# Three groups of DMAs for a position bias move from SyncE's instruction stream to ScalarE's, in a two-layer attention and feed-forward kernel on eight cores

## The chip, the cores and the metric

The kernel runs on the 8 cores of one Trainium2 chip. Each core computes one row of the batch on its own: no core waits for another. The metric is the device time in microseconds (us) of the slowest core. TensorE (PE) does the matrix products, VectorE (DVE), ScalarE (ACT) and GpSimd (POOL) the rest; SyncE (SP) issues DMAs. ScalarE can issue DMAs too, out of the same instruction stream as its arithmetic. The profile calls the two streams of transfers q1 (issued by SP) and q10 (issued by ACT). Both are carried by the same 16 DMA engines of the core.

## The reference, cut to what matters

```
x   = x + xattn0(layernorm(x), ctx, rel_bias)     # 16 heads, bias by relative position
x   = x + moe(layernorm(x))                       # 8 experts, the best one for each token
x   = x + xattn1(layernorm(x), ctx)               # 16 heads, no position bias
out = x + ffn(layernorm(x))                       # ternary weights, a low-rank side path

bias   = rel_bias[bucket(key - token)]            # [16 heads, 512 tokens, 64 keys], layer 0 only
scores = einsum('bhtd,bhsd->bhts', q, k) + bias
```

For a core, x is [512, 256] in f32 and ctx is [64, 256]. Beyond a certain distance every key falls into the last bucket of its side, so only the first 160 tokens (TB) have a bias that differs among the 64 keys.

## The kernel before, in words

The 512 tokens are cut into two chunks of 256: chunk 0 holds the later tokens, chunk 1 the earlier ones, which include the 160 with a bias. A piece of work has a name and a chunk (`q0/1`: the queries of layer 0 for chunk 1). The order of the pieces on every engine is written out by hand in the table PROGRAMS, one text for each engine, and each engine runs its list strictly in order; semaphores join the engines.

The part of the program that matters here is layer 0's attention:

- ACT: `k0` builds a table, `bl` copies the bias lines out of PSUM, `x0` copies transposed x, `es` and `et` take sums over the expert weights `ew_s` (L630), `q0/0` and `q0/1` round the queries to bf16 (L575), `st` takes sums over the two feed-forward weights (L669, L673), `t0` copies the maxima (L586), `we0` scales the first experts, `s0` takes exponentials (L595), and so on.
- PE: `m0/c` computes scores for the maxima of chunk c, `t0/c` transposes the maxima, `s0/c` computes the final scores (L1224, and L1229 for the bias), then `w0`, `v0` and `d0` the sums, `r0/c` spreads the inverses (L1288), `o0/c` is the output product.

The bias goes through HBM. PE forms a table of 48 bias lines (16 heads in three bf16 parts, 224 relative positions each), ACT copies it to the tile `lines`, and one DMA writes it to `ld` (bias_lines) in HBM. Two pairs of DMAs then read it back, sliding along a line: `bias_keys` (piece `bm`) fills `bmax` for the maxima, 128 x 16 and 32 x 16 pieces of 64 bf16 values (128 bytes); `bias_tokens` (piece `bt`) fills `bst` for the scores, twice 64 x 24 pieces of 160 bf16 values (320 bytes). `m0/1` on PE waits for `bmax_loaded`, and `s0/1` on PE for `bst_loaded`. Nothing else reads them.

In the kernel before, all this is issued by SP, among the loads of the weights: `lines_out` (`bl`), `bias_keys` and `bias_tokens` are steps of SP's list, and SP waits there for `lines_ready` and `lines_stored`. ACT issues two DMAs in all, the constants and the bias table at the very start. Each weight is loaded with one piece for each of 128 partitions: 16 KB long for the experts (`ew`), 8 KB for `wp` and `wfc`, 4 KB for `wvo` and `wkq`, 2 KB for `bvo`.

Of the kernel before, what the change touches and what calls it, by code (L numbers as in the profile page):

```python
# [27 lines left out]
P = 128  # L28
B, T, D = 8, 512, 256
S = 64  # L30
H, DH = 16, 16
# [7 lines left out]
NP = H // 2  # L39
# [4 lines left out]
TB = 160  # L44
NL = TB + S
# [48 lines left out]
for _name, _width in dict(rw=KT * E, rb=E, gate=1, bq=KT, bk=KT).items():  # L94
# [29 lines left out]

PROGRAMS = {
    "sp": """
        lx/0 lx/1 lq0/0 le/0 lk0/0 lc/0 ls/0 bl/0 lp/0 lf/0 bm/0 lv0/0 bt/0 lk1/0 lr/0 lv1/0 lb/0 ya/0 yb/0 ya/1 yb/1
    """,
    "pool": """
        n0a/0 n0a/1 kb0/0 eb/0 n1a/0 n1a/1 e0/0 e1/0 e0/1 e1/1 n2a/0 kb1/0 n2a/1 ub/0 n2b/0 n3a/0 n2b/1 n3a/1 c0/0 c1/0  # L130
        c2/0 c3/0 c0/1 c1/1 c2/1 yb/0 ya/0
    """,
    "act": """
        k0/0 bl/0 x0/0 x0/1 es/0 et/0 q0/0 q0/1 st/0 t0/0 we0/0 s0/0 we1/0 w0/0 t0/1 v0/0 we2/0 d0/0 s0/1 yf/0 w0/1 d0/1
        v0/1 x1/0 yw/0 we3/0 g/0 e0/0 x1/1 e1/0 h/0 yg/0 g/1 e0/1 e1/1 h/1 x2/0 tf/0 q1/0 x2/1 t1/0 q1/1 s1/0 yx/0 w1/0
        t1/1 v1/0 d1/0 s1/1 tu/0 w1/1 d1/1 v1/1 x3/0 tw/0 l/0 c0/0 x3/1 c1/0 l/1 c2/0 c3/0 c0/1 c1/1 c2/1 c3/1
    """,
# [17 lines left out]
def homes(name, c):  # L155
    return HOMES.get(f"{name}/{c}", HOMES.get(name, ()))


def turn(name, c, i=0):

    at = ORDERS["pe"].index((name, c))
    own = homes(name, c)
    return 1 + own[:i].count(own[i]) + sum(homes(n, k).count(own[i]) for n, k in ORDERS["pe"][:at])
# [7 lines left out]
def run(engine, pieces):  # L171

    assert {name for name, _ in ORDERS[engine]} == set(pieces), engine
    for name, c in ORDERS[engine]:
        pieces[name](c)
# [7 lines left out]
def first_tile(c):  # L183

    return (CH - 1 - c) * I


def cols(c):
    return slice(first_tile(c) * P, first_tile(c) * P + W)


def tiles(c):
    return slice(first_tile(c), first_tile(c) + I)
# [55 lines left out]
def xattn_ffn(nc, x, ctxT, wq0, wk0, wkq1, wvo, rel, ew, eb3r, bvo, wfc, wp, u, vfb, con, out):  # L249
    es = ExitStack()  # L250
    with es:
        def sb(name, shape, dt=F32):
            return es.enter_context(nc.sbuf_tensor(name, shape, dt))

        def sem(name):
            return es.enter_context(nc.semaphore(name))
# [44 lines left out]
        lines = sb("lines", [3 * H, NL], BF16)  # L301
        bmax = sb("bmax", [P, 2, H * S], BF16)
        bst = sb("bst", [P, 3, NP, TB], BF16)
# [44 lines left out]
        ld = nc.dram_tensor("bias_lines", (3 * H, NL), BF16, kind="Internal").ap()  # L348
# [10 lines left out]
        zeroed, sel_ready = sem("zeroed"), sem("sel_ready")  # L359
# [5 lines left out]
        relp_ready, lines_ready, lines_stored, bmax_loaded, bst_loaded = (  # L365
            sem(n) for n in ("relp_ready", "lines_ready", "lines_stored", "bmax_loaded", "bst_loaded"))
# [23 lines left out]
        def place(name, c, i=0):  # L390

            b_ = homes(name, c)[i]
            return Place(bank[b_], ready[b_], freed[b_], turn(name, c, i))
# [3 lines left out]
        @block.sync  # L397
        def _(sp):
            y_rows = out.rearrange("(t p) d -> p t d", p=P)

            def load(sem_, *pairs):

                def piece(c):
                    for dst, src in pairs:
                        sp.dma_start(dst, src).then_inc(sem_, 16)
                return piece

            def lines_out(c):
                sp.wait_ge(lines_ready, 1)
                sp.dma_start(ld, lines[:]).then_inc(lines_stored, 16)  # L410

            def bias_keys(c):

                sp.wait_ge(lines_stored, 16)
                sp.wait_ge(zeroed, 1)
                for tile, rows in enumerate((P, TB - P)):
                    src = bass.AP(ld.tensor, tile * P, [[1, rows], [NL, H], [1, S]])
                    sp.dma_start(bmax[0:rows, tile].rearrange("p (h s) -> p h s", h=H), src).then_inc(bmax_loaded, 16)

            def bias_tokens(c):  # L420

                sp.wait_ge(lines_stored, 16)
                for half in range(2):
                    src = bass.AP(ld.tensor, half * NL, [[1, S], [2 * NL, 3 * NP], [1, TB]])
                    sp.dma_start(bst[half * S:(half + 1) * S].rearrange("p a n t -> p (a n) t"), src).then_inc(bst_loaded, 16)

            def store(ii):
                def piece(c):
                    i = first_tile(c) + ii
                    sp.wait_ge(y_ready[ii][c], 1)  # L430
                    sp.dma_start(y_rows[:, i], y[:, i]).then_inc(stored, 16)
                return piece

            run("sp", dict(
                lx=lambda c: load(ld_x[c], (xs[0][:, tiles(c)], x[:, tiles(c)]))(c),
                lc=load(ld_ctx, (ctx_s[:], ctxT)), lq0=load(ld_wq0, (wq0_s[:], wq0)), lk0=load(ld_wk0, (wk0_s[:], wk0)),
                lk1=load(ld_wkq1, (wkq1_s[:], wkq1)),
                lv0=load(ld_wvo[0], (wvo_s[0][:], wvo[0])), lv1=load(ld_wvo[1], (wvo_s[1][:], wvo[1])),
                lr=load(ld_rt, (eb_s[:], eb3r)), le=load(ld_moe, (ew_s[:], ew)), lb=load(ld_b, (bvo_s[:], bvo)),
                lp=load(ld_wp, (wp_s[:], wp)), lf=load(ld_fc, (wfc_s[:], wfc)), ls=load(ld_side, (u_s[:], u), (vfb_s[:], vfb)),  # L440
                bl=lines_out, bm=bias_keys, bt=bias_tokens, ya=store(0), yb=store(1)))
            sp.wait_ge(stored, 16 * TT)

        @block.gpsimd
# [105 lines left out]
        def _(act):  # L550
# [19 lines left out]
            def rounded_q(l):  # L570
                def piece(c):
                    act.wait_ge(place(f"q{l}", c).ready, place(f"q{l}", c).turn)
                    src = place(f"q{l}", c).psum[:].rearrange("p (k t) -> p k t", k=KT)
                    if l == 0:
                        act.activation(qb[l][:, :, cols(c)], src, ACT.Copy).then_inc(qb_ready[l], 1)  # L575
                    else:
                        act.wait_ge(ld_con, 16)
                        for m in range(KT):
                            ins = act.activation(qb[l][:, m, cols(c)], src[:, m], ACT.Identity, bias=bq_s[:, m:m + 1])
                        ins.then_inc(qb_ready[l], 1)  # L580
                return piece

            def maxima(l):
                def piece(c):
                    act.wait_ge(place(f"t{l}", c).ready, place(f"t{l}", c).turn)
                    act.activation(mT[l][:, cols(c)], place(f"t{l}", c).psum[:].bitcast(BF16)[:, 0:W],  # L586
                                   ACT.Copy).then_inc(place(f"t{l}", c).freed, 1)
                return piece

            def probabilities(l):  # L590
                def piece(c):
                    for j in range(PJ):
                        at = place(f"s{l}", c, j)
                        act.wait_ge(at.ready, at.turn)
                        act.activation(prob[l][:].rearrange("p (m j) t -> p j m t", m=KT)[:, j, :, cols(c)],  # L595
                                       at.psum[:].rearrange("p (m t) -> p m t", m=KT),
                                       ACT.Exp, scale=SCALES[l]).then_inc(at.freed, 1)
                return piece
# [22 lines left out]
            def line_copy(c):  # L621
                act.wait_ge(place("bl", c).ready, place("bl", c).turn)
                act.activation(lines[:], place("bl", c).psum[0:3 * H, 0:NL], ACT.Copy).then_inc(lines_ready, 1)
                act.wait_ge(lines_ready, 1)
                act.sem_inc(place("bl", c).freed, 1)

            def expert_sums(k):
                def piece(c):
                    act.wait_ge(ld_moe, 16)
                    act.activation(ewl[:, k], ew_s[:, k], ACT.Abs, scale=SHIFT / SHIFT_E, accum_out=ews[:, k:k + 1]).then_inc(ew_sums, 1)  # L630
                    act.wait_ge(ew_sums, k + 1)
                return piece
# [73 lines left out]
            def hidden(j):  # L706
# [12 lines left out]
                return piece  # L719

            run("act", dict(
                k0=tables, bl=line_copy, q0=rounded_q(0), q1=rounded_q(1), t0=maxima(0), t1=maxima(1),
                s0=probabilities(0), s1=probabilities(1),
                v0=weighted_sums(0), v1=weighted_sums(1), w0=sums(0), w1=sums(1), d0=inverses(0), d1=inverses(1),
                es=expert_sums(0), et=expert_sums(1), **{f"we{ep}": high_experts(ep) for ep in range(4)},
                g=route, h=onehots, e0=gated(0), e1=gated(1),
                st=row_sums, yf=rounded(wfc_s, sfcr, fc_rounded, 0, FT // 2), yg=rounded(wfc_s, sfcr, fc_rounded, 1, FT // 2),
# [792 lines left out]
```

## Time and profile before

| | us |
|---|---|
| median of the 2 runs shown | 129.68 (128.72 and 130.65) |
| the profiled execution, its own time | 129.35 |
| span of its slowest core (core 4) | 127.6 |
| spans of the 8 cores | 124.2 to 127.6 |

| engine (core 4) | busy us | share |
|---|---|---|
| PE | 100.1 | 78% |
| DVE | 87.7 | 69% |
| ACT | 70.6 | 55% |
| POOL | 46.7 | 37% |

The time of a run lies a little over the span of its slowest core: here 129.35 beside 127.6. A row of a timeline gives the start in us from the first instruction, the duration, the engine, the line of the kernel, the operation and its tiles; in square brackets stands how long the engine had been idle before it and what released it. "SPq" and "ACTq" are DMA-issuing instructions of SP and ACT: their duration is the time for which they held their instruction stream, not that of the transfer. "To landing" is the time from the start of the issue until the data is there.

### The profile page before, as it was taken

What the parts mean: (1) busy time and instruction counts of PE and PEld (TensorE: products, weight loads), DVE (VectorE), ACT (ScalarE), POOL (GpSimd) and SP (SyncE); (2) the same over time, 40 slices, a digit from 0 to 9 for tenths busy, and PEclk for the clock granted to TensorE, in tenths of its full rate; (3) what the DMA queues carried; (4) which work ended last, traced back from release to release, by engine and by line L of the source; (5) the groups of instructions that cost most, each with busy time, mean ns of one, the idle gap of its engine ahead of it and who ended that gap; (6) DMA issues with size and microseconds to landing.
All of it is one profiled execution on the core that took longest, in us unless ns stands there. A gap on an engine that the chain in (4) does not pass through costs nothing. (4 is left out here: it accounts for less than half of the span.)

```text
span 127.6 us, 2242 instructions; the slowest of 8 cores (124.2 to 127.6 us)
## 1 busy us (share of the span) xinstructions
PE 100.1 (78%) x773; PEld 63.5 (50%) x773; DVE 87.7 (69%) x226; ACT 70.6 (55%) x144; POOL 46.7 (37%) x70
## 2 busy tenths in 40 slices
PE   0006986668729698999999899797989988898990
PEld 0004764224417564745443347464457676787860
DVE  1076028979480267896999999877788695299873
ACT  4012299997840665747946105607784475898600
POOL 8322006000006911027908780203930603579630
PEclk9999999999995999999999999999999999999998
DMA  2999898979894000000000000000000000000022
GB/s 30 192 359 303 273 335 292 110 191 124 156 258 158 3 0 5 0 0 0 0 0 0 5 0 0 5 0 0 5 0 0 5 0 0 5 0 0 0 82 82
DMA packets 8478, 9.50 MB, mean 75 GB/s; under 512 B 6124, under 2 KB 7060, under 8 KB 8084
## 3 DMA queue, kind: packets, MB, share of 16 engines
q1 hardware_dynamic: 8276, 9.11, 27.5%
q10 hardware_dynamic: 192, 0.26, 0.9%
q8 instruction: 6, 0.10, 0.3%
q14 instruction: 4, 0.03, 0.1%
HBM read 8.82 MB, written 0.55 MB: 73 GB/s over the span
## 5 line engine op out<-in xcount | busy, mean ns | idle before, releaser
L462 POOL TENSOR_TENSOR rstd<-ve,neghalf 128x2 f32<-128x2 f32 x8 | 5.6, 701 | 30.2 <-DVE ve L856 30.2
L540 POOL TENSOR_TENSOR ew_s<-prob 128x512 f32<-128x512 f32 x7 | 8.7, 1239 | 3.2 <-ACT prob L712 3.0
L1054 DVE TENSOR_TENSOR ewl<-ew_s,ewh 128x512 f16<-128x512 f32 x8 | 9.4, 1224 | 0.1
L595 ACT ACTIVATE prob<-ps_r 128x512 f32<-128x512 f32 x8 | 4.6, 602 | 7.7 <-PE ps_r L1231 7.7
L1224 PE MATMUL ps_r<-q,kd 32*128 32x256 f32 x32 | 5.7, 468 | 3.9 <-issue 2.8
L1128 PE MATMUL ps_r<-ohb,relp 32*48 32x224 bf16 x1 | 0.3, 348 | 9.5 <-DVE relp L752 9.5
L863 DVE TENSOR_SCALAR xn<-x,mv,rstd 128x256 f32<-128x256 f32 x16 | 6.7, 461 | 1.3 <-POOL rstd L462 1.1
L472 POOL TENSOR_TENSOR kb<-kraw,con_s 128x512 bf16<-128x512 f32 x4 | 4.1, 1042 | 8.5 <-DVE kd L767 8.5
L850 DVE BATCH_NORM_STATS2 st<-x 128x6 f32<-128x256 f32 x8 | 3.0, 414 | 6.0 <-DMA x<-x 5.7
L518 POOL CAST ebp<-eb_s 24x256 bf16<-24x256 f32 x1 | 0.4, 386 | 17.1 <-DMA eb_s<-eb 17.1
L893 DVE TENSOR_REDUCE mx<-ps_r 128x8 bf16<-128x512 f32 x10 | 6.4, 682 | 0.4 <-PE ps_r L1097 0.4
L1097 PE MATMUL ps_r<-wvo_s,att 128*128 128x256 f32 x20 | 5.2, 391 | 1.3 <-issue 0.8
L912 DVE TENSOR_TENSOR att<-ps_r,num 128x512 f32<-128x512 f32 x3 | 2.1, 692 | 5.5 <-PE ps_r L1288 5.3
L718 ACT ACTIVATE ewh<-prob 128x512 f16<-128x512 f32 x8 | 5.0, 630 | 0.3
L1224 PEld LDWEIGHTS ps_r<-q,kd 32*128 32x128 f32 x32 | 2.7, 208 | 4.9 <-issue 4.7
L565 ACT ACTIVATE xT<-ps_r 128x512 f32<-128x512 f32 x2 | 1.2, 597 | 7.0 <-PE ps_r L1154 7.0
L630 ACT ACTIVATE ewl<-ew_s 128x2048 f16<-128x2048 f32 x2 | 3.8, 1910 | 2.2 <-DMA ew_s<-ew 2.2
L489 POOL TENSOR_TENSOR x<-x,num 128x512 f32<-128x512 f32 x2 | 2.6, 1289 | 6.6 <-ACT att L656 6.6
L837 DVE SCALAR_TENSOR_TENSOR ewl<-ew_s,sc,ewh 128x1024 f16<-128x1024 f32 x4 | 4.9, 1256 | 0.0
L1128 PEld LDWEIGHTS ps_r<-ohb,relp 32*48 32x48 bf16 x1 | 0.1, 110 | 9.5 <-issue 9.5
L1097 PEld LDWEIGHTS ps_r<-wvo_s,att 128*128 128x128 f32 x20 | 3.6, 190 | 2.2 <-issue 1.2
L637 ACT ACTIVATE ewh<-ew_s,sc 128x1024 f16<-128x1024 f32 x4 | 4.6, 1147 | 0.0
(401 smaller groups left out, 362.1 us busy)
## 6 DMA issues: line engine op xcount, KB each, us to landing
ew_s<-ew SPq DMA_DIRECT2D x1, 2048.0 KB, 13.7
wp_s<-wp SPq DMA_DIRECT2D x1, 1024.0 KB, 9.4
wfc_s<-wfc SPq DMA_DIRECT2D x1, 1024.0 KB, 12.2
wvo_s<-wvo SPq DMA_DIRECT2D x2, 512.0 KB, 6.9
bst<-bias_lines SPq DMA_DIRECT2D x2, 480.0 KB, 11.1
x<-x SPq DMA_DIRECT2D x2, 256.0 KB, 6.6
wkq_s<-wkq SPq DMA_DIRECT2D x1, 512.0 KB, 13.6
out<-x SPq DMA_DIRECT2D x4, 128.0 KB, 1.9
```

The lines of the kernel that those rows point to most:

```text
L462: pool.tensor_tensor(rstd[n][:, tiles(c)], ve[n][:, tiles(c)], neghalf[:, tiles(c)], ALU.pow).then_inc(ln_rstd[n], 1)
L472: pool.tensor_tensor(kb[l][:, m].rearrange("p (h s) -> p h s", s=S), bc(kraw[l][:, m], 1, 2 * PJ), bc(c_s["hmask"], 2, S), ALU.mult).then_ ...
L540: pool.tensor_tensor(sq[:, ms, cols(c)], relu[:, ms, cols(c)], relu[:, ms, cols(c)], ALU.mult).then_inc(sq_ready[j][c], 1)
L595: act.activation(prob[l][:].rearrange("p (m j) t -> p j m t", m=KT)[:, j, :, cols(c)], at.psum[:].rearrange("p (m t) -> p m t", m=KT), ACT ...
L637: act.activation(ewh[:, :, EP[ep]], ew_s[:, :, EP[ep]], ACT.Copy, scale=sc[:, G_MOE, C_EW:C_EW + 1]).then_inc(ewh_ready, 1)
L718: act.activation(rh[:, ms, cols(c)], relu[:, ms, cols(c)], ACT.Square).then_inc(rh_ready[j][c], 1)
L837: dve.scalar_tensor_tensor(ewl[:, :, EP[ep]], ew_s[:, :, EP[ep]], sc[:, G_MOE, C_EW:C_EW + 1], ewh[:, :, EP[ep]], ALU.mult, ALU.subtract). ...
L863: dve.tensor_scalar(xn[n][:, i], xs[n][:, i], mv[n][:, i, 0:1], rstd[n][:, i:i + 1], ALU.subtract, ALU.mult).then_inc(xn_ready[n], 1)
L893: dve.tensor_reduce(mx[l][:, first_tile(c) + i].rearrange("p (j r) -> p j r", j=PJ)[:, :, 2 * m:2 * m + 2], at.psum[:].rearrange("p (j h s ...
L1054: dve.tensor_tensor(rl[:, ms, cols(c)], sq[:, ms, cols(c)], rh[:, ms, cols(c)], ALU.subtract).then_inc(rl_ready[j][c], 1)
L1097: last = pe.matmul(dst, lhsT, rhs, start=n == 0, stop=n == len(terms) - 1)
L1224: pe.matmul(dst[j], kd[l][ROW[j], m].rearrange("p c s -> p (c s)"), q32[l][ROW[j], m, cols(c)], start=True, stop=False)
```

## The change: what it does

`lines_out`, `bias_keys` and `bias_tokens` leave SP's list and its code. The DMA of the bias lines becomes the last instruction of ACT's `line_copy`, which already waits there for `lines_ready`. `bias_keys` and `bias_tokens` become two new steps of ACT, `bm/0` and `bt/0`, between `et/0` and `q0/0`, with the same two pairs of transfers and the same waits. Nothing is changed in the other orders, tiles, PSUM banks and amounts.

```diff
 PROGRAMS = {
     "sp": """
-        lx/0 lx/1 lq0/0 le/0 lk0/0 lc/0 ls/0 bl/0 lp/0 lf/0 bm/0 lv0/0 bt/0 lk1/0 lr/0 lv1/0 lb/0 ya/0 yb/0 ya/1 yb/1
+        lx/0 lx/1 lq0/0 le/0 lk0/0 lc/0 ls/0 lp/0 lf/0 lv0/0 lk1/0 lr/0 lv1/0 lb/0 ya/0 yb/0 ya/1 yb/1
     """,
     "act": """
-        k0/0 bl/0 x0/0 x0/1 es/0 et/0 q0/0 q0/1 st/0 t0/0 we0/0 s0/0 we1/0 w0/0 t0/1 v0/0 we2/0 d0/0 s0/1 yf/0 w0/1 d0/1
+        k0/0 bl/0 x0/0 x0/1 es/0 et/0 bm/0 bt/0 q0/0 q0/1 st/0 t0/0 we0/0 s0/0 we1/0 w0/0 t0/1 v0/0 we2/0 d0/0 s0/1 yf/0 w0/1 d0/1
     """,
...
-            def lines_out(c):
-                sp.wait_ge(lines_ready, 1)
-                sp.dma_start(ld, lines[:]).then_inc(lines_stored, 16)
...
                 act.activation(lines[:], place("bl", c).psum[0:3 * H, 0:NL], ACT.Copy).then_inc(lines_ready, 1)
                 act.wait_ge(lines_ready, 1)
                 act.sem_inc(place("bl", c).freed, 1)
+                act.dma_start(ld, lines[:]).then_inc(lines_stored, 16)
+
+            def bias_keys(c):
+
+                act.wait_ge(lines_stored, 16)
+                act.wait_ge(zeroed, 1)
+                for tile, rows in enumerate((P, TB - P)):
+                    src = bass.AP(ld.tensor, tile * P, [[1, rows], [NL, H], [1, S]])
+                    act.dma_start(bmax[0:rows, tile].rearrange("p (h s) -> p h s", h=H), src).then_inc(bmax_loaded, 16)
+
+            def bias_tokens(c):
+
+                act.wait_ge(lines_stored, 16)
+                for half in range(2):
+                    src = bass.AP(ld.tensor, half * NL, [[1, S], [2 * NL, 3 * NP], [1, TB]])
+                    act.dma_start(bst[half * S:(half + 1) * S].rearrange("p a n t -> p (a n) t"), src).then_inc(bst_loaded, 16)
```

ACT's list in the first part of the program, before (the first rows are `k0`, `bl`, `x0`, then `es` and `et`, `q0`, `st`, `t0`):

```order
L623 ACTIVATE lines<-ps_r 48x224
L565 ACTIVATE xT<-ps_at 128x2x256
L565 ACTIVATE xT<-ps_pj 128x2x256
L630 ACTIVATE ewl,ews<-ew_s 128x2048 x2
L575 ACTIVATE qb<-ps_r 128x2x256
L575 ACTIVATE qb<-ps_pj 128x2x256
L669 ACTIVATE tfn,spj<-wp_s 128x1024 x2
```

The same place in the changed kernel:

```order
L604 ACTIVATE lines<-ps_r 48x224
L607 DMA bias_lines<-lines 48x224
L546 ACTIVATE xT<-ps_at 128x2x256
L546 ACTIVATE xT<-ps_pj 128x2x256
L627 ACTIVATE ewl,ews<-ew_s 128x2048 x2
L615 DMA bmax<-bias_lines 128x16x64
L615 DMA bmax<-bias_lines 32x16x64
L622 DMA bst<-bias_lines 64x24x160 x2
L556 ACTIVATE qb<-ps_r 128x2x256
L556 ACTIVATE qb<-ps_pj 128x2x256
L666 ACTIVATE tfn,spj<-wp_s 128x1024 x2
```

One DMA now stands ahead of the copies of transposed x, and four stand between the expert sums and the rounding of the queries.

SP's list, as a difference:

```order
 L405 DMA vfb_s<-vfb 16x272
-L410 DMA bias_lines<-lines 48x224
 L405 DMA wp_s<-wp 128x2048
 L405 DMA wfc_s<-wfc 128x2048
-L418 DMA bmax<-bias_lines 128x16x64
-L418 DMA bmax<-bias_lines 32x16x64
 L405 DMA wvo_s<-wvo 128x1024
-L425 DMA bst<-bias_lines 64x24x160 x2
 L405 DMA wkq_s<-wkq 128x1024
```

What SP has left is the loads, in the same order, with no wait between them.

## Rows read from the trace of the kernel before

**Rows 1.** The list of cores: span and mean granted TensorE clock of each.

```profile
core 1: 126.6 us, clock 0.971
...
core 4: 127.6 us, clock 0.982
```

**Rows 2.** Timeline of core 4, SP's DMA issues (start, duration, line, tiles).

```profile
10.24 0.32 SPq L410 DMA_DIRECT2D bias_lines<-lines  x1
...
17.22 5.79 SPq L418 DMA_DIRECT2D bmax<-bias_lines  x2
...
23.59 1.67 SPq L425 DMA_DIRECT2D bst<-bias_lines  x2
25.30 6.12 SPq L405 DMA_DIRECT2D wkq_s<-wkq  x1
```

**Rows 3.** Core 4, tile bmax (issue, ns, min/median/max), then tile bst (landing).

```profile
L418 SPq DMA_DIRECT2D bmax<-bias_lines x2: 382/2874/5367, 17.2 to 17.6; - x2
...
DMA to landing us min/median/max: 9.5/11.1/12.8
```

**Rows 4.** Timeline of core 4, ACT, from 12 us to 22 us.

```profile
12.06 0.60 ACT L565 ACTIVATE xT<-ps_at 128x512 f32<-128x512 f32 x1 [1.84 <-PE ps_at L1154]
...
19.85 0.60 ACT L575 ACTIVATE qb<-ps_r 128x512 bf16<-128x512 f32 x1
20.74 0.60 ACT L575 ACTIVATE qb<-ps_pj 128x512 bf16<-128x512 f32 x1 [0.28 <-PE ps_pj L1097]
21.23 1.05 ACT L669 ACTIVATE tfn<-wp_s 128x1024 bf16<-128x1024 f32 x1
```

**Rows 5.** Timeline of core 4, PE: first product of `s0/1`, then `r0/0`.

```profile
37.40 0.51 PE L1224 MATMUL ps_r<-q,kd 32*128 32x256 f32 x2 [2.82 <-issue]
...
42.34 0.66 PE L1288 MATMUL ps_r<-con_s,rdx 128*128 128x128 f32 x4
```

**Rows 6.** Core 4 by stretch; PEclk (granted clock) is the third figure from the right.

```profile
38.00:39.00 1.00, 1.00 (x10) 0.72 (x7) 0.00 (x0) 0.00 (x0) 0.00 (x0) 0.50 0.89 299
```

**Rows 7.** DMA packets of q1, core 4, from 20 to 21 us: packets, MB, busy.

```profile
q1 hardware_dynamic: 40, 0.33, 87.1%
```

**Rows 8.** The same from 22 to 22.6 us, then from 22 to 31 us.

```profile
q1 hardware_dynamic: 486, 0.09, 74.3%
...
q1 hardware_dynamic: 3820, 1.22, 84.6%
```

**Rows 9.** The same from 22.6 to 24 us.

```profile
q1 hardware_dynamic: 1638, 0.21, 105.2%
```

**Rows 10.** The same from 31 to 32 us.

```profile
q1 hardware_dynamic: 588, 0.19, 98.8%
```

**Rows 11.** The same from 37 to 39 us, long pieces of weights.

```profile
q1 hardware_dynamic: 204, 0.61, 94.8%
```

**Rows 12.** Packets of both streams from 3.5 to 4.5 us, pieces of 2 KB on both.

```profile
q1 hardware_dynamic: 51, 0.10, 50.1%
q10 hardware_dynamic: 52, 0.11, 39.7%
```

**Rows 13.** The page: all packets of q10, and the landing of a store.

```profile
q10 hardware_dynamic: 192, 0.26, 0.9%
...
out<-x SPq DMA_DIRECT2D x4, 128.0 KB, 1.9
```

**Rows 14.** Timeline of core 1, ACT, then PE's `r0/0`.

```profile
23.93 0.60 ACT L575 ACTIVATE qb<-ps_pj 128x512 bf16<-128x512 f32 x1 [4.49 <-PE ps_pj L1097]
24.42 1.05 ACT L669 ACTIVATE tfn<-wp_s 128x1024 bf16<-128x1024 f32 x1
...
41.09 0.66 PE L1288 MATMUL ps_r<-con_s,rdx 128*128 128x128 f32 x4
```

**Rows 15.** Timeline of core 6, PE: first product of `s0/1`, then `r0/0`.

```profile
35.67 0.48 PE L1224 MATMUL ps_r<-q,kd 32*128 32x256 f32 x2 [0.92 <-issue]
...
39.06 0.66 PE L1288 MATMUL ps_r<-con_s,rdx 128*128 128x128 f32 x4
```

More of the change, by code:

```diff
@@ L406, in load @@
                 return piece
-            def lines_out(c):
-                sp.wait_ge(lines_ready, 1)
-                sp.dma_start(ld, lines[:]).then_inc(lines_stored, 16)
[L412 to L425, printed above, removed]
             def store(ii):
@@ L440, in _ @@
                 lp=load(ld_wp, (wp_s[:], wp)), lf=load(ld_fc, (wfc_s[:], wfc)), ls=load(ld_side, (u_s[:], u), (vfb_s[:], vfb)),
-                bl=lines_out, bm=bias_keys, bt=bias_tokens, ya=store(0), yb=store(1)))
+                ya=store(0), yb=store(1)))
             sp.wait_ge(stored, 16 * TT)
@@ L721, in _ @@
             run("act", dict(
-                k0=tables, bl=line_copy, q0=rounded_q(0), q1=rounded_q(1), t0=maxima(0), t1=maxima(1),
+                k0=tables, bl=line_copy, bm=bias_keys, bt=bias_tokens, q0=rounded_q(0), q1=rounded_q(1), t0=maxima(0), t1=maxima(1),
                 s0=probabilities(0), s1=probabilities(1),
```

## The prediction

> **What bounds the kernel now.** I read the list of cores first. The cores run independently, and core 4 is the slowest with 127.6 us, core 1 has 126.6 [rows 1]. The profiled execution took 129.35 us, 1.75 more than core 4's span; it lies 0.3 below the median of the runs shown (129.68), so I sum against 129.35. The two timelines that I compared agree on what follows the start of `r0/0`, the first use of ACT's inverses: core 4 starts it at 42.34 [rows 5] and ends at 127.6, 85.3 later; core 1 starts it at 41.09 [rows 14] and ends at 126.6, 85.5 later. So the span is the start of `r0/0` plus 85.3, and the question is only what the change does to that start.
>
> What decides that start is seen in the timelines of ACT and PE. ACT rounds the queries at 19.85 and 20.74 and begins its sums over the weights (`st`) at 21.23 [rows 4]; it is busy without a gap until the maxima are copied, and every further step of PE follows from there. Core 1 shows the undisturbed distance: `st` at 24.42, `r0/0` at 41.09 [rows 14], 16.7 us. Core 4 needs 21.1 us (21.23 to 42.34). 2.82 of the surplus is PE's idle time ahead of `s0/1` at 37.40 [rows 5]. The row calls it "issue", but the second bst transfer, issued in the last part of the 1.67 us from 23.59 [rows 2], landed 12.8 us after its issue [rows 3], at about 37: PE waited for bst. After that idle time the granted clock is 0.50, the 1.2 GHz level [rows 6], and `s0/1` takes 4.94 us to the start of `r0/0`, while core 6 at 2.4 GHz takes 3.39 [rows 5, 15]: 1.55 more.
>
> The third view is SP's own timeline. Its two bmax issues hold it for 5.79 us, one of them for 5.37, and the weight load behind the bst pair holds it for 6.12 [rows 2, 3]. Such issues are no cheap instructions here. SP has nothing else to do; ACT has.
>
> **Why they hold the stream.** bmax's first transfer has 128 x 16 pieces, 128 for each of the 16 DMA engines, and one completion. That each piece is a packet of its own shows in q10: 192 packets [rows 13] are 128 + 32 pieces and 2 x 16 completions. When the second bmax issue was about to get through (it ended at 22.97, and a free issue takes 0.38 [rows 3], so at about 22.6), 486 packets had been served since 22.0 [rows 8], 30 of the 129 on each engine. So about 100 were still outstanding: a stream seems to hold about that many for each engine, and the next issue waits until the one ahead has fitted in. The load that followed bst got through at 31.4. By then 129 + 33 + 9 + 97 + 97 = 365 had been put in for each engine, and 3820/16 = 239 were served up to 31.0 [rows 8], some 15 more up to 31.4 [rows 10]: 111 outstanding. Two places give 100 and 111; I take 100.
>
> **The change, part by part.**
> - SP loses five issues and two waits. Its loads go out by about 10 us. The transfers of q1 were kept in order and the DMA engines are busy from 8 us on, so what is ahead of bmax (up to `wfc`) lands as before; `wvo`, `wkq` and the rest follow without the bias between them and land earlier. No engine waits for those, so this brings nothing.
> - The bias lines are issued by ACT: 0.32 us [rows 2], in an idle stretch of 1.84 before the copy at 12.06 [rows 4]. Nothing. If that cover were gone it would cost 0.32. They are in HBM well before 19.85, since they no longer queue behind the weights of q1.
> - The four bias issues stand on ACT at 19.85, ahead of `q0/0`. Behind them wait all of ACT, DVE's copy of the queries (which waits for ACT's), and PE's `m0/0`. No row of the trace before shows this wait; I bound it. The issues alone, if nothing fills up, are 4 x 0.38 [rows 3], or 1.5 us, and up to 2.4 with the bst pair's 1.67 [rows 2]; I take 1.8 for that bound. If the ring holds 100 for each engine, the fourth issue gets through when the third transfer has fitted in: 129 + 33 + 97 - 100 = 159 pieces served. How fast they are served is the whole question.
>
> When q1 is idle, short pieces go at 1638/1.4/16 = 73 per us and engine [rows 9]. But q1 is not idle, and its long pieces pass slowly: 40 per us while those of 8 KB are served, 2.5 for each engine [rows 7]. Now q1 holds the rest of `wfc`, `wvo`, `wkq`, `eb`, `wvo` and `bvo` at once, 1.86 MB and some 0.2 of `wfc`. At 0.305 MB per us [rows 11] that is 6.8 us from about 21.4 (19.85 plus some 1.5 from issue to first piece; a whole store lands in 1.9 [rows 13]). In it each engine serves 3 + 9 + 9 + 3 + 9 + 9 = 42 packets of q1. The one place where both streams were full had 51 packets of q1 and 52 of q10 [rows 12]: one for one. So I let q10 have one short piece for each long one: 42 by 28.9 us (6.8, and 42/64 for the short ones). The other 117 go at about 70 per us in 1.7 us, to 30.6; with the last issue ACT is free at 31.0, **11.1 us late** (bounds: 1.8 us above nothing; and 12.6 if the last 117 go at the 588/16 = 37 of the longer pieces [rows 10]).
>
> The sum: `st` starts 1.1 us after that (the two roundings without a gap), at 32.1. `r0/0` follows 16.7 later, plus the clock: PE stands still from 21 to 31 us, much longer than the 2.8 that took it to 1.2 GHz on core 4, and the price is between 0 and the 1.55 seen there; I take 0.8, since much of PE's work there hides under ACT's `st`. So `r0/0` at 49.6, span 49.6 + 85.3 = 134.9, time 134.9 + 1.75 = **136.7 us**. Against core 4 before (42.34) this is +7.3: +11.1 for ACT, and given back are 2.4 of the bst wait and part of the slow clock. bmax is there at about 32 and bst at about 37 (162 and then 194 further pieces at 37 to 70 per us), while `m0/1` and `s0/1` now come at about 37 and 45: neither waits.
>
> A rule on this: the Trainium skill, "DMA: Bandwidth & Descriptors", section "Queues, rings and completion order", says that a DMA engine takes turns between its queues packet by packet, with typically 9 to 17 descriptors in a packet. The one-for-one counts above agree with turns; if many short descriptors went out in a turn, that would be the rival of the free stream below.
>
> **The rivals.**
> - *A free stream* (10%): q10's pieces are bundled, or simply do not wait for q1's long ones. Then 159 pieces take 2.3 us: ACT is free at 24.1, `st` at 25.2, `r0/0` at 42.7 with 0.8 for the clock, time 129.7. No change, not slower: ACT's loss of 4.3 is paid with the 2.8 of bst and the clock. For it: the 73 per us; against it: the equal counts. It decides if ACT is back before 26.5.
> - *Shared by time* (16%): q10 gets half of each engine. 159 pieces take 4.5 us, ACT is free at 26.3, time 131.9; with a third to a quarter of the engine up to 135.
> - *Cheap issues* (5%): q10 takes everything at once, ACT loses 1.8 us. Core 1 has ACT idle for 4.49 ahead of 23.93 [rows 14], which swallows them, so its `r0/0` stays at 41.09 and it becomes the slowest: 41.1 + 85.3 + 1.75 = 128.2. Even with the best outcome core 1 stands, since it never waited for bst. Against it: 5.37 and 6.12 [rows 2, 3]. The Trainium skill, same page, section "Issuing engines are not separate DMA queues", says that issuing from several engines saves only the initiating time, "usually small relative to the DMA itself"; this rival is that rule applied to ACT.
> - *Slow small pieces* (7%): q1 runs below 0.305 MB per us and the bias pieces at 37 per us, since eight cores fetch them at once: ACT free at 32.5 to 34, time 138 to 141.
>
> **How the numbers follow.** One for one has 62%: ACT free between 29.5 and 32.5, time 134.5 to 138.5, predicted 136.7. The range of 131.5 to 139.5 leaves out the free stream, cheap issues, and the ends of the two other rivals, together a little under 2 in 10. Two per cent of 129.68, about what a measurement can tell, puts the bounds at 127.1 and 132.3. Slower: 62 + 7 + 12 of the shared case = 81%. Within: the free stream, the rest of the shared case and nearly all of the cheap one, 17%. Faster: 2%, since core 1 has no wait to lose.
>
> **What would show it.** In the profile of the changed kernel: ACTq rows of bmax and bst from about 19.9 us, with 8 to 11 us in all, most of it on the second bmax and the two bst issues; the rounding of the queries at about 31; SPq rows all short and over by 10 us; q10 at about one packet for each of q1 between 22 and 28 us; no idle time of PE ahead of `s0/1`; granted clock 0.50 for a while after 31; `r0/0` 85.3 before the end. If the ACTq rows sum to 2 to 5 us, the serving rule is wrong and the time is near 130. If they are long but the time is not, ACT was not what `st` and `r0/0` hang on.

## The result, and the profile after

| | before | after |
|---|---|---|
| median, us | 128.5 (127.5 to 131.1, 10 runs) | 136.9 (136.5 to 137.6, 11 runs) |
| the profiled execution | 129.35 | 137.57 |
| span of its slowest core | 127.6 (core 4) | 135.7 (core 5) |
| ACT starts `st` on that core | 21.23 | 32.37 |
| PE starts `r0/0` on that core | 42.34 | 50.56 |

The changed kernel takes 1.067 times as long as the one before (95% interval 1.063 to 1.072). 136.7 us had been forecast. In some executions the cores of one die run at a lower clock and take longer: the medians here and below are over all executions, the ratios leave those out (three of the four of `e2_bm_only`, which for this reason has no ratio, and four of the ten of each of `e12_pool_hold_order` and `e13_both_holds`).

The first view is the timeline of ACT and its DMA issues on core 5, the slowest after; it answers to [rows 4] and, for the ACTq rows, to [rows 2].

```profile
10.85 0.32 ACTq L607 DMA_DIRECT2D bias_lines<-lines  x1
21.00 6.75 ACTq L615 DMA_DIRECT2D bmax<-bias_lines  x2
27.80 3.56 ACTq L622 DMA_DIRECT2D bst<-bias_lines  x2
31.40 0.60 ACT L556 ACTIVATE qb<-ps_r 128x512 bf16<-128x512 f32 x1 [10.43 <-issue]
32.37 1.06 ACT L666 ACTIVATE tfn<-wp_s 128x1024 bf16<-128x1024 f32 x1
```

ACT is ready to round the queries at 20.97 and does it at 31.40. The 10.43 us between are its own four bias issues, 6.75 and 3.56. On the eight cores this hold is 10.2 to 12.1 us. PE, in the same stretch, has nothing to multiply; these rows of its timeline on core 5 answer to [rows 5].

```profile
32.14 1.25 PE L1094 MATMUL ps_r<-kb,qb 128*128 128x512 bf16 x2 [9.54 <-ACT qb L556]
50.56 0.66 PE L1285 MATMUL ps_r<-con_s,rdx 128*128 128x128 f32 x4
```

`r0/0` starts 8.22 us later than on core 4 before, and the profiled execution is 8.22 us longer (137.57 less 129.35). The rest of the program, 85.1 us after that start, took 85.3 before. So the whole loss lies ahead of `r0/0`. There, `st` is 11.14 us later, and 2.9 are given back: PE no longer waits ahead of `s0/1` (2.82 in [rows 5]), while it still pays for a low clock. The view by stretch on core 5 shows that clock (PEclk, the third figure from the right), as [rows 6] did before:

```profile
24.00:31.00 7.00, 0.00 (x0) 0.00 (x0) 0.00 (x0) 0.00 (x0) 2.63 (x6) 0.54 0.87 252
31.00:41.00 10.00, 8.55 (x21) 2.67 (x21) 7.17 (x18) 8.76 (x24) 2.61 (x3) 0.50 0.53 100
```

PE does nothing from 24 to 31 us, and its granted clock is at the 1.2 GHz level for most of that time (0.54 on average) and for the ten microseconds that follow (0.50). From `st` to `r0/0` core 5 needs 18.19 us; cores 3, 4, 6 and 7 need 16.7, the distance of core 1 before [rows 14], and cores 0, 1, 2 and 5 need 17.8 to 18.2.

How the hold comes about is seen in the packets of the two streams on core 4, where the first bmax issue starts at 19.86. Each pair of lines is one stretch: 20 to 23.5 us (q1 alone), 24 to 25, 26 to 27, 28 to 29, and then 29 to 30 (q10 alone). They answer to [rows 8] and [rows 12].

```profile
q1 hardware_dynamic: 262, 1.08, 94.8%
...
q1 hardware_dynamic: 87, 0.28, 85.7%
q10 hardware_dynamic: 54, 0.01, 8.6%
...
q1 hardware_dynamic: 104, 0.26, 66.7%
q10 hardware_dynamic: 376, 0.05, 34.0%
...
q10 hardware_dynamic: 1111, 0.14, 89.7%
q1 hardware_dynamic: 29, 0.05, 12.9%
...
q10 hardware_dynamic: 454, 0.06, 36.4%
```

For at least 3.6 us after the issue not one packet of q10 is served, while q1 gets 262 from 20 us on, or 16 for each engine; by the start times of the packets the first of q10 is at 23.8, 3.95 us after the issue, and on the eight cores it is 3.9 to 4.4 us. Then the two are served at a like rate, then q10 faster and faster. Up to 30.0 it has had 7 + 54 + 76 + 376 + 514 + 1111 + 454 = 2592 packets (the first seven from 23.5 to 24), 162 for each engine, and ACT rounds the queries at 30.07. The prediction had let ACT go at 159. (Core 5 gives the same number: 2592 packets, the last of them at 31.3, and ACT is free at 31.36.) But 162 is also all of bmax, 129 and 33, and on core 5 q10 serves nothing from 31.3 to 32.4, when bst's first pieces come; a release at any time in such a pause would show the same count. How long each of the four issues took on core 4 is in these rows (ns, min/median/max):

```profile
L615 ACTq DMA_DIRECT2D bmax<-bias_lines x2: 395/3542/6690, 19.9 to 20.3; - x2
L622 ACTq DMA_DIRECT2D bst<-bias_lines x2: 964/1486/2007, 27.0 to 29.1; - x2
```

So the second issue took 6.69 us, the third 2.01 and the fourth 0.96. The second was over at 26.97, when 31 pieces for each engine had been served, and the third at 29.02, when 135 had.

The Trainium skill, "DMA: Bandwidth & Descriptors", section "Queues, rings and completion order", has the engines change queue only at the end of a packet of typically 9 to 17 descriptors. The 14 to 19 pieces of q1 that each engine served on the eight cores between the issue and q10's first piece are near that, though some of them went before that piece can have been there: with q1 empty (`e4_after_st`) it came 1.0 to 1.4 us after the issue. The counts from 26 us on do not test such turns, since q1 was running out: at 26 us 197 of its packets were left, 12 for each engine, at 28 us 29, and at 29 none.

SP was not free of long issues either. Its timeline on core 5:

```profile
7.95 0.60 SPq L405 DMA_DIRECT2D eb_s<-eb  x1
8.59 4.94 SPq L405 DMA_DIRECT2D wvo_s<-wvo  x1
13.57 0.67 SPq L405 DMA_DIRECT2D bvo_s<-bvo  x1
```

With all weights issued in a row, the second wvo load held SP for 4.94 us (2.5 to 4.9 on the eight cores). Nothing stood behind it but bvo.

### The profile page after: what moved, and what is told of

Read it like the earlier page. It is cut to its first block and busy times, and to the rows that moved or that the text cites. A ratio compares the mean times of both kernels' runs of the same rounds, so it can differ in the third digit from the quotient of the medians.

```text
span 135.7 us, 2241 instructions; the slowest of 8 cores (132.5 to 135.7 us)
## 1 busy us (share of the span) xinstructions
PE 102.4 (75%) x773; PEld 63.5 (47%) x773; DVE 87.8 (65%) x226; ACT 70.5 (52%) x144; POOL 46.7 (34%) x70
## 5 line engine op out<-in xcount | busy, mean ns | idle before, releaser
L1094 PE MATMUL ps_r<-kb,qb 128*128 128x512 bf16 x10 | 4.7, 499 | 10.0 <-ACT qb L556 9.5
L1094 PEld LDWEIGHTS ps_r<-kb,qb 128*128 128x128 bf16 x10 | 1.0, 110 | 13.1 <-issue 10.3
L876 DVE COPY q<-ps_r 128x512 f32<-128x512 f32 x1 | 0.7, 692 | 9.9 <-ACT qb L556 9.9
L556 ACT ACTIVATE qb<-ps_r 128x512 bf16<-128x512 f32 x1 | 0.6, 597 | 10.4 <-issue 10.4
```

The costliest lines, as they stand in the source:

```text
L1094: last = pe.matmul(dst, lhsT, rhs, start=n == 0, stop=n == len(terms) - 1)
```

## The experiments

The theory: the time lost is the time for which ACT stands in its own bias issues, and that is how long q10 needs for its first 162 pieces for each engine in competition with what q1 has outstanding. The rivals: the bias transfers cost the time wherever they are issued from; or the weights that go out earlier do; or the bias arrives late and something waits for it.

| run | what differs | median us | ratio to before, 95% |
|---|---|---|---|
| e1_lines_only | only the lines on ACT | 128.08 | 0.998, 0.994 to 1.002 |
| e2_bm_only | lines and bmax on ACT, bst on SP | 137.58 | none |
| e3_q1_quiet | the change, q1 empty behind wfc | 131.88 | 1.032, 1.030 to 1.034 |
| e4_after_st | the change, bias issues behind `st` | 137.07 | 1.073, 1.070 to 1.076 |
| e5_pool | the change, bmax and bst on POOL | 128.46 | 1.004, 0.998 to 1.010 |
| e6_hold_only | before, with a 10 us wait of ACT | 136.13 | 1.062, 1.055 to 1.069 |
| e7_after_warm | the change, PE kept busy meanwhile | 135.66 | 1.061, 1.051 to 1.071 |
| e10_order | e1, other order on PE and DVE | 129.24 | 1.002, 0.997 to 1.007 |
| e11_pool_hold | e5, late weights behind bst | 128.62 | 0.999, 0.994 to 1.003 |
| e12_pool_hold_order | e11 and the other order | 129.25 | 1.003, 0.998 to 1.008 |
| e13_both_holds | e12, first wvo behind bmax | 131.69 | 1.012, 1.005 to 1.018 |

**e1_lines_only: the lines alone.**

```diff
 sp:  ... lc/0 ls/0 [-bl/0-] lp/0 lf/0 bm/0 lv0/0 bt/0 lk1/0 ...
 act, line_copy:
+    act.dma_start(ld, lines[:]).then_inc(lines_stored, 16)
```

> Only the DMA of the bias lines is issued by ACT; the bmax and bst pairs stay on SP in their old places. Theory A (the loss is ACT held by its four bias issues, about 10 us ahead of the queries): ACT loses 0.32 us in an idle stretch, so 128.5 us as before, within 1; the lines land a little earlier, some 5 to 7 us after their issue. Rival B (the loss comes from bias pieces on a second stream that takes turns with the weights): the 4 pieces for each engine are too few to see, also 128.5. Rival C (taking the line DMA out of SP, with its wait, lets the weights pile up and that delays things): 130 or more.

The same time as before. So the lines on ACT cost nothing, and it neither costs nor brings anything that SP issues wp at about 5 us instead of 8.4 to 11.4: this clears the first part of the change (what the later loads bring or cost by going out early is tried in `e5_pool`). All later runs but `e6_hold_only` have the lines on ACT too, and `e10_order` is built on this one.

**e2_bm_only: bmax on ACT, bst left with SP.**

```diff
 sp:  ... lf/0 lv0/0 [+bt/0+] lk1/0 ...
 act: ... es/0 et/0 bm/0 [-bt/0-] q0/0 q0/1 st/0 ...
```

> ACT issues the lines and the bmax pair; the bst pair goes back to SP, behind the first wvo load. Theory A: ACT is held only until the first bmax transfer has fitted in, the 6.8 to 7.1 us of the ACTq bmax row of the changed kernel, so the queries are rounded at about 27.0 to 27.8 instead of 30.1 to 31.4: 3.0 to 3.6 us less than 136.9, about 133.5 us. Rival B (late landing of the bias decides, not the hold): bmax lands no earlier than in the changed kernel, 136 to 137.

Rows of core 3, the slowest: ACT and its issues, SP's bst issue, and PE ahead of `m0/1`.

```profile
19.52 6.37 ACTq L622 DMA_DIRECT2D bmax<-bias_lines  x2
25.93 0.60 ACT L563 ACTIVATE qb<-ps_r 128x512 bf16<-128x512 f32 x1 [6.44 <-issue]
...
15.83 5.98 SPq L413 DMA_DIRECT2D bst<-bias_lines  x2
...
37.12 0.59 PE L1094 MATMUL ps_tp<-kb,qb 128*128 128x512 bf16 x1 [4.86 <-DMA bmax<-bias_lines]
```

The hold is shorter by 4 us (5.8 to 6.7 on the eight cores), yet the median is not. bst's pieces now go ahead of bmax's on the other stream; bmax's second transfer lands 16.9 us after its issue, and PE stands 4.86 us for it. The wait for bmax (1.0 to 4.9 us on the eight cores) had been left out of the 133.5 that the shorter hold alone would give. How much of the time is that wait stays open: the four times go from 134.59, 1.1 us above the forecast, to 139.17, and on cores 4 to 7, where PE waits 2.3 to 3.3 us, the slowest span is 132.2. So this run shows the shorter hold, and settles nothing about the time.

**e3_q1_quiet: the change with nothing behind wfc on q1 until bmax is there.**

```diff
-sp:  ... lp/0 lf/0 lv0/0 lk1/0 ...
+sp:  ... lp/0 lf/0 hold/0 lv0/0 lk1/0 ...
+    hold=lambda c: sp.wait_ge(bmax_loaded, 32)
```

> The changed kernel, but SP issues wvo and all later loads only after bmax has landed, so that behind wfc stream q1 is empty while ACT issues. Theory A with turns (short pieces wait for long ones of q1): once wfc is through, at about 22.5 to 23, 159 pieces go at 70 per us and engine, 2.3 us; ACT is free at about 25.5, the queries follow, about 131 us. Rival D (the hold belongs to the number of pieces, whatever else runs): ACT is held 10 us again, 137 us.

Core 1, the issues of ACT, and the packets from 22 to 23 us:

```profile
19.34 3.56 ACTq L615 DMA_DIRECT2D bmax<-bias_lines  x2
22.94 1.98 ACTq L622 DMA_DIRECT2D bst<-bias_lines  x2
24.97 0.60 ACT L556 ACTIVATE qb<-ps_r 128x512 bf16<-128x512 f32 x1 [5.65 <-issue]
...
q10 hardware_dynamic: 1345, 0.17, 109.8%
q1 hardware_dynamic: 12, 0.03, 8.2%
```

These are the same four issues and the same pieces. With q1 run dry at about 22 us they hold ACT for 5.0 to 6.5 us instead of 10.2 to 12.1. q10 is served at 1345/16 = 84 for each engine and us. Five of the 8.4 us are gone. So most of the hold is there because of q1's backlog.

**e4_after_st: the bias issues behind the weight sums.**

```diff
-act: ... et/0 bm/0 bt/0 q0/0 q0/1 st/0 t0/0 ...
+act: ... et/0 q0/0 q0/1 st/0 bm/0 bt/0 t0/0 ...
```

> The changed kernel with bm and bt behind st on ACT, at about 27.9 us, when the weights of q1 are nearly through. Theory A with turns: ACT is held for about 4 us (1.5 until the first piece, 2.3 for 159 pieces) instead of 10, bmax lands at about 32.5, where m0/1 now has to wait for it (6 us later than before), and bst at about 37 to 38 is in time; about 131.5 us. Rival D: the hold is 10 us again and the time is 136 or more.

Core 4, ACT and PE:

```profile
28.41 1.60 ACTq L615 DMA_DIRECT2D bmax<-bias_lines  x2
30.05 1.71 ACTq L622 DMA_DIRECT2D bst<-bias_lines  x2
31.80 0.38 ACT L567 ACTIVATE mT<-ps_at 128x256 bf16<-128x256 bf16 x1 [3.43 <-issue]
...
33.11 0.58 PE L1094 MATMUL ps_tp<-kb,qb 128*128 128x512 bf16 x1 [7.66 <-DMA bmax<-bias_lines]
```

The hold was 3.3 to 5.4 us, as expected with q1 empty (first pieces 1.0 to 1.4 us after the issue). The time, however, was that of the change. PE waited 6.2 to 9.9 us for bmax ahead of `m0/1`. The expectation had named the late landing (at about 32.5, with a wait of some 6 us at `m0/1`) and still had summed to 131.5: it priced the wait too low. bmax landed at 31.6 to 36.5 us and is needed at 25 to 27, so whoever issues it at 28 pays on the other side. Two losses are thus possible here, ACT's hold and a late bmax, and only one of them is in the change itself.

**e5_pool: the same bias work from POOL.**

```diff
 act, line_copy: issues the lines (as in the change)
-act:  ... et/0 bm/0 bt/0 q0/0 ...
+act:  ... et/0 q0/0 ...
-pool: n0a/0 n0a/1 kb0/0 ...
+pool: n0a/0 n0a/1 bm/0 bt/0 kb0/0 ...
```

> The lines go out from ScalarE as in the change, but bmax and bst are issued by GpSimd, behind its two first sums over the residual stream and ahead of kb0; SyncE has none of them. Theory (what costs is ScalarE standing still in its own issues): no idle 'issue' time ahead of the rounding of the queries, st at 20 to 24 us; bmax's pieces still share the DMA engines with SyncE's weights, so its second part may land only at 28 to 30 and m0/1 wait 1 to 3 us; 129 to 133 us. Rival (the bias pieces themselves, competing with the weights, cost the time, whoever issues them): 136 to 138 us as in the change. Third: GpSimd stands still as ScalarE did and kb0 behind it comes 5 to 10 us late: 134 to 140 us, with m0/0 waiting for kb.

Core 1: POOL's timeline, then PE's first product of `s0/1`, then the packets from 26 to 27 us (q0 is POOL's stream).

```profile
16.88 2.01 POOL L531 DMA_DIRECT2D bmax<-bias_lines  x2 [5.07 <-DMA bias_lines<-lines]
18.88 1.91 POOL L538 DMA_DIRECT2D bst<-bias_lines  x2
...
37.69 0.48 PE L1221 MATMUL ps_r<-q,kd 32*128 32x256 f32 x2 [2.32 <-issue]
...
q0 software_dynamic: 34, 0.13, 71.9%
q1 hardware_dynamic: 31, 0.12, 43.8%
```

Everything of the change is in this kernel but the engine that issues bmax and bst, and the time is the one before. That rejects the rival of the earlier weights, which go out here as in the change. For the rival of the bias pieces it is not quite the same test: POOL reaches its issues at 15.3 to 17.2 us, 3 to 4 us before ACT did, and the pieces travel in bundles. The next run leaves them as they were before, and closes that gap. The four issues hold POOL for 3.9 us in all on every core, with q1 as full as in the change. The pieces go out bundled, 0.13 MB in 34 packets, 3.8 KB each, and take some 60% of the engines' busy time. The Trainium skill, same page, section "SWDGE vs HWDGE vs iDMA", says that descriptors that GpSimd generates are gathered into packets of preferably up to 4096 B; the packets agree nearly: 4096 B for bmax (32 pieces of 128 B), 4160 for bst (13 of 320).

**e6_hold_only: the wait without the change.**

```diff
 act, rounded_q(0), first piece:
+    act.wait_ge(ld_wvo[0], 16)
     act.wait_ge(place("q0", c).ready, ...)
```

> The kernel before with one more wait: ScalarE waits for the first wvo load (it lands at about 30 us) ahead of its rounding of the queries; the bias transfers stay with SyncE where they were. Theory (a hold of ScalarE of about 10 us alone accounts for the change's time): st at 31 to 32, r0/0 16.7 to 18.2 later, 134.7 to 136.9 us. Rival (other things of the change, later landings or contention, make up most of its +8.4): well under, 128 to 132 us.

Core 7, the slowest:

```profile
29.72 0.60 ACT L577 ACTIVATE qb<-ps_r 128x512 bf16<-128x512 f32 x1 [10.25 <-issue]
30.69 1.06 ACT L671 ACTIVATE tfn<-wp_s 128x1024 bf16<-128x1024 f32 x1
...
49.13 0.66 PE L1290 MATMUL ps_r<-con_s,rdx 128*128 128x128 f32 x4
```

With all bias transfers where they were, a hold of 9.2 to 10.5 us alone gives 136.13 us, 6.2% of the change's 6.7%. On average over the cores `st` starts 1.5 us earlier than in the changed kernel (29.96 and 31.50), more than the 0.8 us that are left between the two, so nothing else of the change is needed. The distance from `st` to `r0/0` is again either 16.7 (cores 1, 2, 3 and 6) or 18.2 to 18.4 (the others).

**e7_after_warm: PE kept busy during the hold.**

```diff
-WARM = {"f0/0": 5, "ka0/0": 1}
+WARM = {"f0/0": 5, "ka0/0": 1, "m0/0": 40}
```

> The change, with 40 matmuls of 128x512 on the idle tile ahead of m0/0, which PE works off while ScalarE stands in its issues (PE is idle there for 7 to 11 us; the result does not use them). Theory (the low granted clock after the idle stretch is what lies between 16.7 and 17.8 to 18.2 us from st to r0/0 on half the cores): granted clock 1.0 after the hold, 16.7 on all cores, 135.5 to 136.2 us. Rival (the distance has another cause, or the clock costs nothing at the end): 136.6 to 137.2 us, distances as before.

Core 7 by the same stretches as above:

```profile
24.00:31.00 7.00, 5.51 (x26) 2.31 (x24) 0.00 (x0) 0.09 (x1) 2.67 (x6) 1.00 0.82 213
31.00:41.00 10.00, 7.64 (x47) 3.13 (x49) 8.25 (x21) 8.94 (x25) 2.58 (x3) 0.83 0.57 102
```

The hold is as long as before (10.4 to 11.6 us), the clock through it is at the 2.4 GHz level, and `r0/0` comes 16.7 to 16.9 us after `st` on all eight cores. On the slowest core (core 2 here) `r0/0` is 1.7 us earlier (48.89 for 50.56), and 1.3 of that is the distance (16.85 for 18.19). The median falls by 1.2 us, to 135.66, though the intervals of the two ratios overlap. So the low clock was up to 1.5 us of the slowest core's loss, and the hold the rest.

**e10_order to e13_both_holds: is there a version that beats both?** In the kernel before, ACT waits on most cores for the second half of the queries, for 0.3 to 4.5 us [rows 4, 14]; the timeline of PE on core 1 shows why:

```profile
17.25 1.03 PE L1361 MATMUL ps_r<-vfb_s 16*128 16x16 f32 x4 [3.10 <-DMA vfb_s<-vfb]
```

PE stands for vfb ahead of `sa`, and `q0/1` is behind it. The first try puts `sa` behind it:

```diff
-pe:  ... q0/0 sa/0 ka0/0 q0/1 g0/0 m0/0 ...
+pe:  ... q0/0 ka0/0 q0/1 sa/0 g0/0 m0/0 ...
-dve: ... n0b/1 sa/0 ka0/0 a0/0 q0/0 g0/0 ...
+dve: ... n0b/1 ka0/0 q0/0 sa/0 a0/0 g0/0 ...
```

> The kernel before with only the lines moved to ScalarE (128.1 us, the same as before) and another order of TensorE: q0/0 ka0/0 q0/1 sa/0 for q0/0 sa/0 ka0/0 q0/1, VectorE's ka0, q0 and sa in the like order. In the kernel before TensorE waits 0.5 to 3.1 us for vfb ahead of sa, and ScalarE 0.3 to 4.5 us for q0/1 behind it. Theory (ScalarE's start of st sets the end): st at 20 to 21 us on all cores, r0/0 1 to 2 us earlier on the slowest ones until bst's landing at 35 to 37 us is what s0/1 waits for; 126.0 to 127.5 us. Rival (the end hangs on bst or on another input there): 128 us, with the time back as idle time ahead of s0/1.

`st` did start at 19.8 to 21.6 us on all cores, and the time did not move (ratio 1.002). On cores 0, 4 and 5 PE then stood 1.0 to 1.4 us ahead of `s0/1`, on cores 3, 4 and 6 it stood 1.1 to 1.5 for bmax, and on cores 0, 1, 3, 5 and 7 the five filler matmuls ahead of `f0` took 2.34 us where they take 1.24, with the clock at its 1.2 GHz level. The rival held in the main: with `st` earlier, the end hangs on the bias, and in part on the clock.

The next two runs make the bias come earlier, with POOL issuing it and SP holding back the weights that are needed late:

```diff
-sp:  ... lf/0 lv0/0 lk1/0 ...
+sp:  ... lf/0 lv0/0 hold/0 lk1/0 ...
+    hold=lambda c: sp.wait_ge(bst_loaded, 32)
```

> As the run with GpSimd issuing bmax and bst (128.5 us), and SyncE waits behind the first wvo load until bst has landed before it issues wkq, eb, the second wvo and bvo, which are needed late. Theory (what is left on these cores is the landing of the bias behind and between the weights of q1, PE's idle time ahead of s0/1 of 1.6 to 2.3 us): bst lands at 29 to 32 instead of 36 to 37, no idle time of TensorE ahead of s0/1, r0/0 16.7 after st on all cores; the slowest then are those where vfb comes late, st about 24.5 and r0/0 41.2: 127.3 to 128.5 us. Rival (the weights held back are needed soon, or the bias does not go faster alone): 128.5 to 131 us, with idle time ahead of a matmul that reads wvo or at x1.

No core waits ahead of `s0/1` any more, as expected (bmax is waited for by 0.9 us at most); the slowest are cores 0 and 4, where `st` starts at 24.50 and 23.80 (4.33 and 2.01 us of waiting for `q0/1`), with `r0/0` at 41.16 and 41.29. One bound is gone, the other is as high: 128.62.

```diff
-pe:   ... q0/0 sa/0 ka0/0 q0/1 g0/0 m0/0 ...
+pe:   ... q0/0 ka0/0 q0/1 sa/0 m0/0 g0/0 ...
-dve:  ... n0b/1 sa/0 ka0/0 a0/0 q0/0 g0/0 m0/0 ...
+dve:  ... n0b/1 ka0/0 q0/0 sa/0 a0/0 m0/0 g0/0 ...
-pool: ... bm/0 bt/0 kb0/0 ...
+pool: ... bm/0 kb0/0 bt/0 ...
```

> The same with TensorE's order q0/0 ka0/0 q0/1 sa/0 m0/0 g0/0, VectorE's in the like order and GpSimd's kb0 between the bmax and the bst issues, so that neither the wait for vfb nor the landing of bst is ahead of the weight sums. Theory (both waits together set the end, which is why removing one alone brought nothing): st at 20 to 21 us on every core, mT at 27 to 28, r0/0 at 37 to 38.5, span 122.5 to 124, 124.3 to 125.8 us, faster than before by 2 to 3.5%. Rival (bmax, landing at 25 to 28 us, or VectorE's maxima become the bound at once): 127 to 129 us.

Missed: six cores are at spans of 124.1 to 126.1, but cores 1 and 5 at 127.3 and 127.2. Core 5 of this run, and core 0 of the next:

```profile
29.30 0.58 PE L1094 MATMUL ps_tp<-kb,qb 128*128 128x512 bf16 x1 [2.62 <-DMA bmax<-bias_lines]
```

```profile
33.92 1.13 PE L1094 MATMUL ps_nd<-wvo_s,ctx_s 128*64 128x256 f32 x4 [3.55 <-DMA wvo_s<-wvo]
```

The first is a wait for bmax, the rival that had been named. The last run tries to take it away by holding the first wvo load too:

```diff
-sp:  ... lf/0 lv0/0 hold/0 lk1/0 ...
+sp:  ... lf/0 keys/0 lv0/0 hold/0 lk1/0 ...
+    keys=lambda c: sp.wait_ge(bmax_loaded, 32)
```

> The run before with one more wait of SyncE: the first wvo load too goes out only when bmax has landed (the other weights when bst has). Theory (on the two slowest cores of the run before, 1 and 5, TensorE waited 2.0 and 2.6 us for bmax, which shared the DMA engines with wvo): bmax lands 1 to 1.5 us earlier, wvo at 32 to 34 and not waited for by more than 0.5; slowest r0/0 at 40.5 to 41, 127.5 to 128.5 us. Rival (bmax was held up by wfc, not by wvo, or va0 now waits for wvo): 129 us or more, no gain.

bmax's wait falls to at most 1.3 us, and up to 3.55 us of waiting for wvo take its place: slower by 1.2%, as the rival had it. From 8 to 28 us the DMA engines are busy for 91 to 102% of every four microseconds on core 5 in the last two runs, and vfb, wfc, bmax and wvo are needed at about the time they come; in these runs moving one pushed the next. No version that beats the kernel before was found.

## Why the prediction was right, and where it was not

- **That the four issues hold ACT, and that the end follows ACT: right.** Shown by e6 (the hold without the change gives nearly all of the time) and by e5 (the change without the hold gives none).
- **What must be served before ACT is free: the number right, the rule behind it only in part.** When the fourth issue ended, 157 to 164 pieces for each engine had been served on the eight cores, against 159. By the same rule (room for 100, and each issue waits until the one ahead has fitted in) the second issue is through after 29 pieces, and it was after 14 to 37. But the third would be through after 129 + 33 - 100 = 62, and it took 85 to 143; in `e3_q1_quiet` the fourth got through after 139 to 150. Since 162 is all of bmax, the match at the fourth is in part luck. What holds the third issue stays open.
- **When the service starts: wrong.** The prediction took 1.5 us from issue to first piece; it was 3.9 to 4.4, behind 14 to 19 long pieces of q1 on each engine. The lines show the same: issued at 9.72, first served after 14.0, where q1's pieces are 16 KB long. With q1 empty (e4) it was about 1.
- **One for one: right for two microseconds only.** The counts from 24 to 26 us are 161 and 130. After that q10 got four and eight for each of q1, while q1's last 12 pieces for each engine went; the prediction was right that q1 lasts to about 28.9 (its last packet starts at 28.7), but let it last equally long on every engine, at one for one. How much of the change from one to eight is due to engines whose q1 was already empty is not shown. The prediction had 42 pieces of q10 served by 28.9; it was about 130. The late start and the faster service cancel nearly: ACT free at 30.0 on core 4 where 31.0 had been worked out, a hold of 10.2 us for 11.1. The total was near for a reason that was only half right, so the rule of one for one should not be carried on.
- **Where core 5 starts: not foreseen.** It reached its issues at 21.0 instead of 19.85, because ew landed at 16.9 us there, where it had landed at 15.8 on core 4 before. That is +1.1 us on the slowest core; the hold was 0.7 shorter.
- **The clock: a term of the right size, on average.** 0.8 was taken between 0 and 1.55; measured, it is not a value between but either 0 or 1.1 to 1.5 (0.7 on average over the cores), and the slowest core had 1.5. With the 0.3 us by which `st` was later (32.37 for 32.1) this makes `r0/0` 50.56 instead of 49.6, and the profiled execution 137.57 instead of 136.7; the median, 136.9, is nearer.
- **Loads of SP all short: wrong.** One is held for 2.5 to 4.9 us. When it got through at 13.5 us on core 5, 525 packets of q1 had been served and about 1,650 put in ahead of that load: some 70 for each engine were outstanding, not the 100 of the short pieces. It cost nothing, since bvo is needed late.
- **wp and wfc land as before: nearly.** wfc lands at 22.8 to 24.9 us, before at 22.5 to 24.0, half a microsecond later on average. Nobody waited.
- **No wait at `m0/1` or `s0/1`: right.** PE's longest idle time at `m0/1` is 0.2 us, at `s0/1` none.

## What to carry to other kernels

In this kernel a DMA issue on an engine that computes was no short instruction: it lasted while pieces of the issues ahead of it waited to be served. Count the pieces for each DMA engine, and ask what the other stream has outstanding at that time, before moving an issue to an engine on the critical path. The same transfers from an engine with nothing behind them, or from one whose issue does not depend on the backlog (here POOL), cost nothing in these runs. And ask for every piece of data both when its issue ends and when it lands; in `e4_after_st` the first was short, and the second lost as much.

## What the runs showed of the hardware that was not expected

- The first piece of the second stream was served after 14 to 19 long pieces of the other on each engine, 3.9 to 4.4 us after the issue, where it takes 1.0 to 1.4 us with the other stream empty. For the next two microseconds it got about 0.8 pieces for one of the other, and far more as the other ran out. What sets the ratio was not tried.
- Four issues from POOL took 3.9 us in all on every core, with q1 full, where the same four took 10.2 to 12.1 us on ACT, 5.0 to 6.5 on ACT with q1 dry at 22 us, and 3.3 to 5.4 with q1 empty.
- The low clock after 7 to 11 us without work on PE cost 1.1 to 1.5 us on half of the cores and nothing on the other half. What decides between the two stays open.
